# The last feed-forward: only the chosen pairs of token and expert, moved by indirect transfers

### What does this kernel compute?

```python
x = hidden_states.reshape(-1, H)
probs = jax.nn.softmax(x @ gate_w.T, axis=-1)
w, idx = jax.lax.top_k(probs, TOP_K)          # TOP_K = 2
w = w / jnp.sum(w, axis=-1, keepdims=True)
combine = jnp.zeros((T, E), x.dtype).at[jnp.arange(T)[:, None], idx].add(w)

def step(acc, inputs):
    gup, dn, ce = inputs
    g, u = jnp.split(x @ gup.T, 2, axis=-1)
    acc = acc + ce[:, None] * (jax.nn.silu(g) * u @ dn.T)
    return (acc, None)
out, _ = jax.lax.scan(step, jnp.zeros_like(x), (gate_up_proj, down_proj, combine.T))
```

### What does the change do?

The last step ranks the chosen pairs of token and expert with two products and a chain of small VectorE operations. Each of the 4,096 pairs gets a slot; the slots of one expert fill whole tiles of 128, so there are always 39 tiles, some of them partly empty. GpSimd sends each token's normed row to its two slots in DRAM (32 indirect transfers of 128 rows of 512 bytes), over zeros written there beforehand. SP reads the tiles back once all rows are sent. For each tile TensorE turns the rows, multiplies them with the gate and up weights of one expert, whose number it reads from a register, turns the gated rows back and multiplies with the down weights. ScalarE stores each result; when all 39 are stored, GpSimd gathers each token's two result rows (32 more indirect transfers), VectorE weights and adds them, and TensorE turns the sums for the addition to the stream. Taken out are the table's way through DRAM and the loop over all experts, the functions' lines from L2171 on. The diff is cut to its core:

```diff
--- before.py
+++ after.py
+                if cleared_late is not None:
+                    pool.memset(cleared_late, 0.0).then_inc(late_cleared, 1)
...
+                    sp.wait_ge(late_cleared, 1)
...
+    TG = NT // GROUPS
+    TILES = (2 * TG * P + E * (P - 1)) // P
+    ALL = GROUPS * TILES
...
+        xs_dram = [nc.dram_tensor(f"l3f_xs{g}", (TILES * P, D), F32).ap() for g in range(GROUPS)]
+        ys_dram = [nc.dram_tensor(f"l3f_ys{g}", (TILES * P, D), F32).ap() for g in range(GROUPS)]
+        rows = k.s1.rearrange("p (t d) -> p t d", d=D)
+        loads = [*((xs.rearrange("(j p) d -> p j d", p=P), zeros[:, :].unsqueeze(1).to_broadcast([P, TILES, D])) for xs in xs_dram),
+                 (weight[:, :, 0:2 * FT, :].rearrange("p e j f -> p e (j f)"), A["L3_ffn_gate_upT"].rearrange("e p f -> p e f")),
+                 *((weight[:, e, 2 * FT:, :], A["L3_ffn_downT"][e].rearrange("(j p) d -> p j d", p=P)) for e in range(E))]
...
+                    for c in range(NC):
+                        for i in range(4):
+                            mm = pe.transpose(k.bank(4 + c)[:, P * i:P * (i + 1)], k.xn_tile(4 * c + i), k.mat("ident"))
+                        mm.then_inc(turned, 1)
+                    pe.wait_ge(chosen_done, 1)
+                    pe.matmul(k.bank(1, P), chosen[:, :, :].rearrange("p e t -> p (e t)"), k.mean_mat[:, :], start=True, stop=True)\
+                        .then_inc(totals_done, 1)
+                    pe.wait_ge(matrix, 7)
+                    pe.matmul(k.bank(3, P), earlier[:, :], chosen[:, :, :].rearrange("p e t -> p (e t)"), start=True, stop=False)
+                    pe.wait_ge(totals_copied, 1)
+                    pe.matmul(k.bank(2, E * GROUPS), totals[:, :], in_block[:, :, :].rearrange("p e g -> p (e g)"), start=True, stop=True)\
+                        .then_inc(counted, 1)
+                    pe.matmul(k.bank(3, P), totals[:, :], same[:, :], start=False, stop=True).then_inc(ranked, 1)
...
+                    dve.wait_ge(step, 9 + GROUPS)
+                    dve.wait_ge(ranked, 1)
+                    for g in range(GROUPS):
+                        dve.scalar_tensor_tensor(slot_of[:, :, TG * g:TG * (g + 1)],
+                                                 base[:, g, :].unsqueeze(2).to_broadcast([P, E, TG]), float(P),
+                                                 k.bank(3, P).rearrange("p (e t) -> p e t", t=NT)[:, :, TG * g:TG * (g + 1)],
+                                                 ALU.mult, ALU.add).then_inc(step, 1)
...
+                    dve.tensor_copy(slot[:, :, :], slot_f[:, :, :]).then_inc(slots_ready, 1)
...
+                    sp.wait_ge(weights_landed, 16 * len(loads))
...
+        PARTS = [list(range(TILES * g, TILES * (g + 1)))[i:i + 4] for g in range(GROUPS) for i in range(0, TILES, 4)]
...
+                @block_.gpsimd
+                def _(pool):
+                    for g in range(GROUPS):
+                        for t in range(TG * g, TG * (g + 1)):
+                            for b in range(2):
+                                pool.indirect_dma_start(xs_dram[g], bass.IndirectOffsetOnAxis(slot[:, b, t:t + 1], 0),
+                                                        rows[:, t, :], None).then_inc(sent[g], 16)
+                    for t in range(NT):
+                        if t % TG == 0:
+                            pool.wait_ge(stored[t // TG], 16 * TILES)
+                        for b in range(2):
+                            pool.indirect_dma_start(gathered_rows[b][:, t, :], None, ys_dram[t // TG],
+                                                    bass.IndirectOffsetOnAxis(slot[:, b, t:t + 1], 0)).then_inc(gathered[t // 4], 16)
+                    for c in range(NC):
+                        pool.wait_ge(gathered[c], 16 * 8)
+
+                @block_.sync
                 def _(sp):
+                    for n, tiles_ in enumerate(PARTS):
+                        g = tiles_[0] // TILES
+                        if tiles_[0] % TILES == 0:
+                            sp.wait_ge(sent[g], 16 * 2 * TG)
+                        sp.dma_start(tokens_in[:, tiles_[0]:tiles_[-1] + 1, :],
+                                     xs_dram[g][P * (tiles_[0] - TILES * g):P * (tiles_[-1] + 1 - TILES * g), :].rearrange("(j p) d -> p j d", p=P))\
+                            .then_inc(read[n], 16)
+                    for n in range(len(PARTS)):
+                        sp.wait_ge(read[n], 16)
+
+                @block_.tensor
+                def _(pe):
+                    experts = [pe.value_load(expert[0:1, j:j + 1], min_val=0, max_val=E - 1) for j in range(ALL)]
+
+                    def turn(j):
+                        if j in first_read:
+                            pe.wait_ge(read[first_read[j]], 16)
+                        if j >= 2:
+                            pe.wait_ge(x_copied, j - 1)
+                        pe.transpose(k.bank(6 + j % 2, P), tokens_in[:, j, :], k.mat("ident")).then_inc(turned, 1)
+
+                    def hidden_turn(j):
+                        pe.wait_ge(gated, j + 1)
+                        if j >= 1:
+                            pe.wait_ge(h_copied, j)
+                        for f in range(FT):
+                            mm = pe.transpose(k.bank(4)[:, P * f:P * (f + 1)], h[:, j % 2, P * f:P * (f + 1)], k.mat("ident"))
+                        mm.then_inc(h_turned, 1)
+
+                    def down(j):
+                        pe.wait_ge(h_copied, j + 1)
+                        if j >= 1:
+                            pe.wait_ge(out_copied, j)
+                        for f in range(FT):
+                            mm = pe.matmul(k.bank(5, P), ht[:, j % 2, f, :], weight[:, experts[j], 2 * FT + f, :],
+                                           start=(f == 0), stop=(f == FT - 1))
+                        mm.then_inc(out_done, 1)
+
+                    turn(0)
+                    for j in range(ALL + 2):
+                        if j + 1 < ALL:
+                            turn(j + 1)
+                        if j < ALL:
+                            pe.wait_ge(x_copied, j + 1)
+                            if j >= 2:
+                                pe.wait_ge(acted, j - 1)
+                            pe.matmul(k.bank(j % 2), xt[:, j % 2, :], weight[:, experts[j], 0:FT, :].rearrange("p f d -> p (f d)"),
+                                      start=True, stop=True).then_inc(gate_done, 1)
+                            if j >= 2:
+                                pe.wait_ge(gated, j - 1)
+                            pe.matmul(k.bank(2 + j % 2), xt[:, j % 2, :], weight[:, experts[j], FT:2 * FT, :].rearrange("p f d -> p (f d)"),
+                                      start=True, stop=True).then_inc(value_done, 1)
+                        if 0 <= j - 1 < ALL:
+                            hidden_turn(j - 1)
+                        if j >= 2:
+                            down(j - 2)
                     for c in range(NC):
+                        pe.wait_ge(mixed_done, 4 * (c + 1))
+                        for i in range(4):
+                            mm = pe.transpose(k.bank(c)[:, P * i:P * (i + 1)], mixed[:, 4 * c + i, :], k.mat("ident"))
+                        mm.then_inc(back_turned, 1)
+
+                @block_.scalar
+                def _(act):
+                    for j in range(ALL + 2):
+                        if j < ALL:
+                            act.wait_ge(gate_done, j + 1)
+                            if j >= 2:
+                                act.wait_ge(gated, j - 1)
+                            act.activation(silu[:, j % 2, :], k.bank(j % 2), ACT.Silu).then_inc(acted, 1)
+                        if j >= 2:
+                            u = j - 2
+                            act.wait_ge(out_done, u + 1)
+                            act.copy(results[:, u, :], k.bank(5, P)).then_inc(out_copied, 1)
+                            act.wait_ge(out_copied, u + 1)
+                            act.dma_start(ys_dram[u // TILES][P * (u % TILES):P * (u % TILES + 1), :], results[:, u, :]).then_inc(stored[u // TILES], 16)
+                    for g in range(GROUPS):
+                        act.wait_ge(stored[g], 16 * TILES)
+
+                @block_.vector
+                def _(dve):
+                    for j in range(ALL + 2):
+                        if j < ALL:
+                            dve.wait_ge(turned, j + 1)
+                            if j >= 2:
+                                dve.wait_ge(value_done, j - 1)
+                            dve.tensor_copy(xt[:, j % 2, :], k.bank(6 + j % 2, P)).then_inc(x_copied, 1)
+                        if 0 <= j - 1 < ALL:
+                            u = j - 1
+                            dve.wait_ge(value_done, u + 1)
+                            dve.wait_ge(acted, u + 1)
+                            if u >= 2:
+                                dve.wait_ge(h_turned, u - 1)
```

(149 more changed lines are left out.)

47 lines of the change are left out of this document (26 added, 21 removed).

### Where does the old version spend its time?

One profiled execution on the slowest core, in us unless ns is written; L12 is line 12 of the kernel. 1 busy time (PEld: TensorE's weight loads), 2 busy tenths in 40 slices (PEclk: granted clock), 3 DMA queues, 4 the chain that ended last, 5 costly groups with the idle time before them and its releaser, 6 DMA issues. The chain is left out here.

```text
span 3222.7 us, 43686 instructions
## 1 busy us (share of the span) xinstructions
PE 2866.9 (89%) x15302; PEld 1309.3 (41%) x15334; DVE 2043.4 (63%) x3714; ACT 1741.2 (54%) x3498; POOL 369.1 (11%) x311
## 2 busy tenths in 40 slices
PE   6489999999998889888755999999999999969999
PEld 3223232323223544543223455554545455434444
DVE  4499999999927857854542757657676676732222
ACT  4326666666666755754312757557665665722222
POOL 0330000000003413410001110101101010003000
PEclk8779999999999999998976999999999999979999
DMA  0232020000002001000022110101001010042000
GB/s 22 83 46 31 4 27 1 1 1 1 1 1 74 2 27 53 2 8 10 30 88 51 40 25 16 40 1 40 20 21 40 1 40 1 1 132 52 1 1 13
DMA packets 70893, 84.69 MB, mean 26 GB/s; under 512 B 13674, under 2 KB 56084, under 8 KB 70164
## 3 DMA queue, kind: packets, MB, share of 16 engines
q1 hardware_dynamic: 65364, 74.56, 10.2%
q10 hardware_dynamic: 5312, 7.34, 0.7%
HBM read 52.23 MB, written 4.26 MB: 18 GB/s over the span
## 5 line engine op out<-in xcount | busy, mean ns | idle before, releaser
L960 DVE TENSOR_REDUCE tops<-psum 128x1 f32<-128x512 f32 x960 | 606.7, 684 | 61.6 <-PE psum L890 58.2
L936 ACT ACTIVATE probs_t<-psum 128x1024 f32<-128x1024 f32 x512 | 498.0, 1021 | 269.4 <-PE psum L917 269.2
L1897 ACT ACTIVATE probs<-psum,neg_max,unscale_l3a 128x512 f32<-128x512 f32 (+3 forms) x640 | 452.2, 713 | 114.1 <-DVE neg_max L1943 112.4
L1934 DVE TENSOR_REDUCE tops<-psum 128x1 f32<-128x512 f32 (+2 forms) x576 | 351.2, 618 | 164.7 <-PE psum L1788 161.8
L1815 PE MATMUL psum<-mats,probs 128*128 128x128 f32 x2176 | 335.1, 278 | 14.4 <-ACT probs L1897 4.8
L890 PE MATMUL psum<-ks_l1a,qs_l1a 96*128 96x512 bf16 x960 | 334.8, 388 | 3.7 <-DVE tops L960 3.7
L1815 PEld LDWEIGHTS psum<-mats,probs 128*128 128x128 f32 x2176 | 253.4, 141 | 178.3 <-issue 61.2
L1763 PE MATMUL psum<-probs_t,scratch 128*64 128x512 f32 (+3 forms) x1280 | 313.3, 555 | 4.9 <-ACT probs_t L1911 3.9
L917 PE MATMUL psum<-qs_l1a,ks_l1a 99*128 99x512 bf16 x1024 | 305.2, 380 | 0.9 <-ACT probs_t L936 0.4
L906 PE MATMUL psum<-probs_t,scratch 128*32 128x512 f32 x2048 | 272.7, 605 | 0.6 <-ACT probs_t L936 0.6
L1784 PE MATMUL psum<-scratch,q_parts 128*128 128x512 f16 (+3 forms) x640 | 225.3, 352 | 52.2 <-ACT probs L1897 35.7
(11 more groups left out here) (349 smaller groups left out, 4261.6 us busy)
## 6 DMA issues: line engine op xcount, KB each, us to landing
xpos<-in_const_xpos SPq DMA_DIRECT2D x8, 1024.0 KB
q_parts<-halves SPq DMA_DIRECT2D x128, 64.0 KB, 2.0
scratch<-halves SPq DMA_DIRECT2D x128, 64.0 KB, 2.0
k_low<-halves SPq DMA_DIRECT2D x128, 64.0 KB, 2.0
xe_l3f<-combine_dram SPq DMA_DIRECT2D x4, 2048.0 KB
w_l2f<-in_L_ffn_w ACTq DMA_DIRECT2D x2, 2048.0 KB, 11.2
up_l3f<-in_L_ffn_gate_upT SPq DMA_DIRECT2D x1, 4096.0 KB
qs_l1a<-pieces_dram SPq DMA_DIRECT2D x27, 128.0 KB
```

Of the source, the lines that this page charges most:

```text
L936: act.activation(probs_t[:, n % 4, :], k.psum[:, 2 * CH * (n % 2):2 * CH * (n % 2) + 2 * CH], ACT.Exp, scale=8.0 ** -0.5).then_inc(exped, 1)
L960: dve.tensor_reduce(tops[:, b % 2, m // NC, m % NC:m % NC + 1], ring_bank(e), AX.X, ALU.max)\
L1897: act.activation(probs[:, b % 2, n % 4, CH * j:CH * j + w], k.bank(c % S_BANKS, w), ACT.Exp, scale=unscale[:, h:h + 1], bias=neg_max[:, n ...
L1934: dve.tensor_reduce(tops[:, n % 2, j:j + 1], bank, AX.X, ALU.max).then_inc(part_max, 1)
```

### How fast was the old version?

| | |
|---|---|
| median of 3 runs | 3221.02 us (3220.42 to 3221.84) |
| the profiled execution | 3224.48 us, its span 3222.7 us |
| PE busy | 2866.9 us (89%) |
| DVE, ACT, POOL busy | 2043.4, 1741.2, 369.1 us |
| gate products of the last step (L2213) | 132.7 us, 256 passes |
| value products (L2220) | 132.1 us, 256 passes |
| down products (L2229) | 130.4 us, 256 passes |

### What did the forecast say?

TensorE was taken to bound the last layer's products: 331 us, less 168 for tiles, 15 for read back, last store and tail, and 90 for indirect transfers, saves 58 us; likeliest 3163 us, range 3110 to 3220.

### Did it help?

Run time went down by 3.4%.

With the change the kernel took 3112.12 us (median of 4 runs, 3108.30 to 3116.40) against 3221.40 us (3220.42 to 3221.84): 0.9662 of the time, 95% interval 0.9645 to 0.9678, 109 us less. The profiled execution took 3108.72 us, its span 3106.9 us.

What follows compares the result with a forecast made beforehand.

Steps and rivals of the forecast that it cites:

- What bounds the stretch: Last layer's products: TensorE sets the end, 768 passes taking 331 us, with silu and gating running beside it.
- The price of a tile: Tile loop: 3.9 us of TensorE passes a tile, 4.3 us with register addressing, so 168 us for 39 tiles.
- The transfers: Around the tiles: 32 scatters and 32 gathers on GpSimd, serial, 1.4 us each, 90 us in all.
- The feared case of 2.8 us each: GpSimd's indirect transfers all exposed, 179 us, kernel near 3252 us; slower by over 0.2% was given 0.16.
- the prediction's break-even: Price of each of the 64 indirect transfers at which the change would save nothing: 2.3 us.
- The start: Head of last step: loads end about 2885 us, the ranking hides under them, scatters start where the old products did.
- The sum: Whole kernel: 331 us of old products less 168, 15 and 90 us, so 58 us saved.
- the edges: Around tiles and transfers: read back 3 us, last store 3 us, final weighting, transposes and additions 9 us; 15 together.

### Why was the prediction right in its direction and its range, and half short in size?

**The main cause.** The kernel is 109 us faster because TensorE streams far fewer columns. Before, 384 products of 512 columns in two passes each made 393 thousand; now 39 tiles of 3,712 make 145 thousand (per tile two products of 512 and four of 128 columns, in two passes each, and five transposes of 128). The products' stretch fell from 331.9 to 127.4 us, busy to 126.1 us. The kernel before, computing only 3 of its 8 experts (147 thousand columns), took 125.8 us there: dense or sorted, the columns set the time. Of the 204.5 us saved, about 93 are paid back around the tiles (scatters and read back 44.4, last store and gathers 43.1, a longer end 5.9), and the head of the step gets 3.6 us longer.

**What bounds the stretch: right.** It was said that TensorE sets the end and that the other engines fit beside it. In the tile loop TensorE is busy in 126.1 of 127.4 us, VectorE in 61.5, ScalarE in 33.6.

**The price of a tile: the step that failed.** It was put at 4.3 us, 168 us for 39, with 0.19 us for each of the eight short passes of the down product, read from the router's 32 passes in 5.95 us (the router scores the tokens, 8 columns a pass), and 0.4 us for the register addressing. A tile took 3.16 us, the loop 127.4 us: 41 of the missing 50 us. Of the 1.14 us by which a tile was priced too high, 0.62 are the down passes (0.90 us instead of 1.52), 0.40 the addressing and 0.14 the five transposes (0.54 us instead of 0.68); over 39 tiles that is 24, 16 and 5 us, and the start and end of the loop take 4 us back.

The largest of these comes from the router's row, which was read as if TensorE ran at full speed. In that stretch of the kernel before, the granted clock was 0.60 of full speed (0.50 is the lower level, 1.2 GHz, and 1.00 the upper, 2.4 GHz): TensorE had stood for 2.95 us ahead of the router, and the clock, still at 1.00 then, fell to 0.50 while the router ran. With 12 filler products ahead of the router the clock was 1.00 and the same 32 passes took 3.63 us, 0.11 us each; the tiles' down passes run at the same 0.11 us. Memory traffic is not the reason: with the weights' loads moved from the norm to behind the ranking, the DMA engines were busy to only 0.07 beside the router, and at a clock of 0.56 it still took 6.35 us. That 0.11 us fits both kinds of pass is a coincidence of sizes. In the tiles a quarter of the 0.43 us for 512 columns gives 0.107 us for 128. In the router 8 columns would take 0.007 us by the same sum; there the weight loads were busy for all 3.50 us of the stretch at full clock, which points at them, though no run took them apart.

The tiles' weight loads, 0.192 us each on average, hide behind the passes: eight of them begin and end within 0.97 us. The Trainium skill's page "TensorE: Matmul & The Clock Gate" says in "Step-by-step: what each phase is for" that the engine pulls a weight load ahead of running matmuls, so that the next weights load while this product streams. The trace agrees: the down passes follow one another at 0.11 us with a load of 0.192 us for each. The register addressing cost nothing that shows: the passes alone make 3.15 of the 3.16 us.

**The transfers: mechanism right, size a little high.** They were said to be serial, all exposed, and 1.4 us each, 90 us. They took 1.26 us each, 81 us. With half of them left out the step was 38.5 us shorter, so they are on the path at both ends. With half of the rows in each the pace only fell to 1.20 us, so the price is one of count. The feared case of 2.8 us each did not come; the prediction's break-even was at 2.3. The Trainium skill's page "DMA: Bandwidth & Descriptors" gives, in "Anatomy of one DMA — SWDGE (gpsimd) path", 2.0 us plus the bytes at 436 GB/s for one transfer from GpSimd, an estimate of 2.15 us for 64 KB; the trace has 2.2 us from issue to landing for the scatters, which agrees, and 2.5 us for the gathers, somewhat more. But a transfer starts 1.26 us after the one before it did, so the landing is paid once at the end of a row of them and not 32 times.

**The start: right in size, by two errors that cancel.** Loads were expected to end about 42 us into the step and to hide the ranking, so that the scatters start where the old products did. The scatters started 3.6 us later than that (46.5 us into the step, against 42.9). The rate of 160 GB/s was an average over a stretch with idle time (at that rate 6.3 MB take 39 us, not the 25 us given for them); the loads ran at 364 GB/s, and were all but over when the ranking began (the DMA share falls from 1.04 to 0.11 there). But the ranking didn't run beside them: SP took 7.00 and 16.67 us to issue the loads, the barrier behind the norm waited for SP, and all compute engines stood for 16.6 us. With the weights issued during the scatters instead, the step was 15.1 us shorter and the kernel took 3096.7 us. That the scatters began within 4 us of the forecast is luck.

**The sum.** Predicted 58 us, measured 107.5 in the step: 41 from the tiles, 9 from the transfers, 2 from the edges, less 4 for the later start, make 48 of the 50 us. Another 1 us is the products' stretch before, 331.9 us where 331 was taken (768 passes at 0.426 us would make only 327), and rounding is the rest. The range of 3110 to 3220 us held 3112 us only at its edge: two of the four runs took 3108 us.

### What carries over to other kernels?

Before a row is used as the price of an instruction, read the granted clock of its own stretch: the same short passes took 0.19 us each at 0.60 and 0.11 us at 1.00. Indirect transfers are priced by their number, 1.26 us for one of 128 rows here, so a sorted order pays when the columns that it saves are worth more than scatter and gather together; in this kernel 205 us against about 93 us with the edges. And a list of loads "beside" a short phase holds that phase's barrier for as long as the issuing engine needs to get them out.

### What did the runs show of the hardware that was not expected?

Issuing can be the cost: eight loads of 256 KB held SP for 16.67 us in the norm and for 16.51 us when they were issued during the scatters, while in the kernel before one issue for the same 2 MB took 0.82 us. The same 4 MB load of the gate and up weights took 0.38 us to issue when nothing lay ahead of it and 7.00 us behind the zeros, so what is already queued counts; and behind the 4 MB load one issue of 2 MB took 0.82 us and eight of 256 KB took 16.51 us, so the cut into eight counts too, or the tile they go to, which differs as well. Which limit lies behind it, no run shows.

The scatters' pace, 1.26 us, didn't move when the memory traffic beside them rose from 51 to 198 GB/s: from the first to the last start of the 32 it is 39.5 us in both runs, 2880.7 to 2920.2 us with the change, and with the weights' loads issued beside them (line view: duration min/median/max in ns, first and last start):

```profile
L2285 POOL DMA_INDIRECT l3f_xs<-scratch,slot_l3f x32: 954/958/1306, 2866.3 to 2905.8; - x32
```

The part ahead of the change varies by 4 to 9 us from one execution to another. The first scores of the second layer, the same code in all kernels, begin near 195 us or near 200 us, with the old last step as with the new one. The kernel before with 3 experts (line view as above, for PE):

```profile
L890 PE MATMUL psum<-ks_l1a,qs_l1a x960: 377/379/634, 195.3 to 895.9; 96*128 96x512 bf16 x192
```

The kernel with the change:

```profile
L895 PE MATMUL psum<-ks_l1a,qs_l1a x960: 377/379/634, 195.2 to 895.8; 96*128 96x512 bf16 x192
```

The change with half of the transfers:

```profile
L895 PE MATMUL psum<-ks_l1a,qs_l1a x960: 376/379/635, 200.4 to 900.9; 96*128 96x512 bf16 x192
```

In the profile of the kernel before it was 199.9 us, so 4.7 of the 8.3 us arose there. The rest arose later: from these scores to the attention's last output product it takes 2638.6 us in the profile with the change and 2642.2 us in the one of the kernel before; four of the other five profiles have 2642 us and one, with the new last step, 2639.3 us. So the profiled spans differ by 115.8 us and the step by 107.5; the median of the runs, 109 us, lies between. What makes either difference stays open.
